# Stage 1 of a three-part layer: softmax kept in PSUM, its one-hot mask in PSUM, and other orders of instructions

### What is the reference?

```python
x = x + xattn(layernorm(x), ctx)     # ctx: 128 x 257 x 256
x = x + attn(layernorm(x))           # gate, state scan over 32 tokens, layernorm with gamma and beta
x = x + ffn(layernorm(x))            # 256 -> 1024, squared relu, -> 256
...
def xattn(encoder_hc, decoder_hq):   # w1, w2, w3: thirds of w_sim
    Sim = (encoder_hc @ w1)[:, :, None] + (decoder_hq @ w2)[:, None, :] \
        + einsum('bid,bjd->bij', encoder_hc * w3, decoder_hq) + b_sim[0]
    A = softmax(Sim, axis=2)
    hq_hat = einsum('bij,bjd->bid', A, decoder_hq)
    Batt = softmax(max(Sim, axis=2), axis=1)
    hc_bar = einsum('bi,bid->bd', Batt, encoder_hc)[:, None, :]
    hc_hat = broadcast_to(hc_bar, encoder_hc.shape)
    feats = concatenate([encoder_hc, hq_hat, encoder_hc * hq_hat, encoder_hc * hc_hat], axis=-1)
    return feats @ W_qv + b_qv
...
def attn(x):                         # only its start lies in the loop below
    gate = sigmoid(einsum('bld,ed->ble', x, Wg) + bg)
    xg = x * gate
    ...
```

### What does the change do?

The exponentials stay in the bank of the scores (PSUM), and VectorE scales them from there into `prob` in SBUF; the scores of the next group therefore wait for that scaling and not for the exponentials. The mask is copied once into a free corner of another PSUM bank and read there. The rest are other orders: ScalarE does all three exponentials before it copies the next group's `hc`, and weighs `hc` and takes the tanh last; VectorE makes `hcqT` ahead of `zT_lo`, the three small operations of the second softmax ahead of `hq_lo`, and `gated` in the next step; GpSimd swaps two pairs.

```diff
+            own_ps = feat_ps[:, 500:500 + NB]
...
 # TensorE, score(g)
                     at_least(pe, neg_max_ready, g)
-                    at_least(pe, exp_done, g)
+                    at_least(pe, prob_ready, g)
...
 # ScalarE, end of step(g)
-                    if g + 1 < GROUPS:
-                        copy_hc(g + 1)
                     if has_a:
-
                         at_least(act, neg_max_ready, g + 1)
                         at_least(act, scored, g + 1)
-                        at_least(act, prob_turned, g - 1)
-                        at_least(act, hq_ready, g - 1)
                         at_least(act, row_rec_ready, g)
-                        act.activation(prob[p][:, :], score_ps[:, 0:J], ACT.Exp, bias=neg_max[:, 0:1],
+                        act.activation(score_ps[:, 0:J], score_ps[:, 0:J], ACT.Exp, bias=neg_max[:, 0:1],
                                        accum_out=row_sum[:, 0:1]).then_inc(exp_done, 1)
-                    if g + 1 < GROUPS:
-                        weigh_hc(g + 1)
-                    if has_a:
                         at_least(act, neg_top_ready, g + 1)
...
-                    if has_c:
-                        tanh_gate(g - 2)
+                    if g + 1 < GROUPS:
+                        copy_hc(g + 1)
                     if has_a:
...
                         act.copy(hc_hi[:, :, :], hc_probT[p][:, 0, :, :]).then_inc(hc_hi_ready, 1)
+                    if g + 1 < GROUPS:
+                        weigh_hc(g + 1)
+                    if has_c:
+                        tanh_gate(g - 2)
...
 # GpSimd, step(g): rstd1 of group g+1 now behind the copy of the last context column,
 # and add_bqv(g + 1) now ahead of the addition of beta
...
 # VectorE
+                def gate(g):
+                    at_least(dve, tanh_done, g + 1)
+                    at_least(dve, gated_stored[g % 2], 16 * ((g - 2) // 2 + 1))
+                    dve.scalar_tensor_tensor(out=gated[g % 2][:, :], in0=gate_th, scalar=1.0, in1=z[:, :],
+                                             op0=ALU.add, op1=ALU.mult).then_inc(gated_ready, 1)
...
 # step(g): right behind layer_norm1(g + 1); nmr2 is now made after hbT
+                    if 3 <= g <= GROUPS:
+                        gate(g - 3)
...
 # behind neg_max: hcqT, then zT_lo (before: zT_lo, then hcqT);
 # then best, bestT, neg_top, and only then hq_lo (before: hq_lo first)
...
                     if has_a:
                         at_least(dve, exp_done, g + 1)
                         at_least(dve, prob_ready, g)
+                        at_least(dve, prob_turned, g - 1)
+                        at_least(dve, hq_ready, g - 1)
                         dve.reciprocal(row_rec[:, :], row_sum[:, :]).then_inc(row_rec_ready, 1)
                         at_least(dve, row_rec_ready, g + 1)
-                        dve.tensor_scalar(prob[p][:, :], prob[p][:, :], row_rec[:, 0:1], None, ALU.mult
+                        dve.tensor_scalar(prob[p][:, :], score_ps[:, 0:J], row_rec[:, 0:1], None, ALU.mult
                                           ).then_inc(prob_ready, 1)
...
-                        dve.tensor_scalar(pick[:, :], own_batch[:, :], top_e[:, 0:1], top_rec[:, 0:1],
+                        dve.tensor_scalar(pick[:, :], own_ps, top_e[:, 0:1], top_rec[:, 0:1],
                                           ALU.mult, ALU.mult).then_inc(pick_ready, 1)
-                    if has_c:
-
-                        at_least(dve, tanh_done, g - 1)
-                        at_least(dve, gated_stored[p], 16 * ((g - 4) // 2 + 1))
-                        dve.scalar_tensor_tensor(out=gated[p][:, :], in0=gate_th, scalar=1.0, in1=z[:, :],
-                                                 op0=ALU.add, op1=ALU.mult).then_inc(gated_ready, 1)
+                    if g >= GROUPS:
+                        gate(g - 2)
...
 # once, ahead of the first step
+                dve.wait_ge(masks_made, 2)
+                dve.tensor_copy(own_ps, own_batch[:, :]).then_inc(masks_made, 1)
```

More of the change, by code:

```diff
@@ L895, in scan_block @@
                     if n == 2:
-                        pe.wait_ge(exp_done, GROUPS)
+                        pe.wait_ge(prob_ready, GROUPS)
                         pe.wait_ge(neg_max_ready, GROUPS)
@@ L1202, in step @@
                         inverse_deviation(rstd2[:, :], ve2[:, :], ve2_done, rstd2_done, g - 1)
-                    if g + 1 < GROUPS:
-                        at_least(pool, hc_ready, g + 1)
-                        inverse_deviation(rstd1[:, :], ve1[:, :], ve1_done, rstd1_done, g + 2)
                     if has_a:
@@ L1212, in step @@
                                          ).then_inc(end_placed, 1)
+                    if g + 1 < GROUPS:
+                        at_least(pool, hc_ready, g + 1)
+                        inverse_deviation(rstd1[:, :], ve1[:, :], ve1_done, rstd1_done, g + 2)
                     if g == 1:
@@ L1236, in step @@
                         place_high(3, 0)
+                    if 1 <= g < GROUPS - 1:
+                        add_bqv(g + 1)
                     if has_c:
@@ L1240, in step @@
                         pool.tensor_tensor(r, r, beta_all[:, :], ALU.add).then_inc(beta_added, 1)
-                    if 1 <= g < GROUPS - 1:
-                        add_bqv(g + 1)
                     if has_b:
@@ L1404, in step @@
                         layer_norm1(g + 1)
+                    if 3 <= g <= GROUPS:
+                        gate(g - 3)
                     if g > 1 and state_at_end(g - 1) is not None:
                         state_sum(state_at_end(g - 1))
-                    if has_c:
-                        at_least(dve, rstd2_done, g - 1)
-                        at_least(dve, z_ready, g - 2)
-                        dve.tensor_scalar(nmr2[:, :], mv2[:, 0:1], rstd2[:, 0:1], -1.0, ALU.mult, ALU.mult).then_inc(nmr2_done, 1)
                     if has_b:
@@ L1419, in step @@
                                           ALU.mult).then_inc(hb_ready, 1)
+                    if has_c:
+                        at_least(dve, rstd2_done, g - 1)
+                        at_least(dve, z_ready, g - 2)
+                        dve.tensor_scalar(nmr2[:, :], mv2[:, 0:1], rstd2[:, 0:1], -1.0, ALU.mult, ALU.mult).then_inc(nmr2_done, 1)
                     if g + 1 < GROUPS:
@@ L1438, in step @@
                                           ).then_inc(neg_max_ready, 1)
[L1439 to L1443, removed]
                     if has_b:
@@ L1450, in step @@
                         dve.tensor_tensor(hcqT[:, :, :], turned, hc_probT[o][:, 0, :, :], ALU.mult).then_inc(hcqT_ready, 1)
+                    if has_c:
+                        at_least(dve, zT_hi_ready, g - 1)
+                        at_least(dve, gate_summed, g - 2)
+                        dve.tensor_tensor(zT_lo[:, :, :], gate_ps[:, 256:256 + D].rearrange("p (k t) -> p k t", k=KD),
+                                          zT_hi[:, :, :].bitcast(F32), ALU.subtract).then_inc(zT_lo_ready, 1)
                     if g == 1:
@@ L1453, in step @@
                         dve.tensor_tensor(wqv_lo, wqv_raw, wqv_hi.bitcast(F32), ALU.subtract).then_inc(wqv_lo_ready, 1)
[L1454 to L1458, removed]
                     if has_a:
@@ L1469, in step @@
                                           ).then_inc(neg_top_ready, 1)
+                    if has_b:
+                        at_least(dve, hq_hi_ready, g)
+                        low_rank_in(g)
+                        at_least(dve, projected, g - 1)
+                        dve.tensor_tensor(hq_lo[:, :, :], turned, hq_hi[:, :, :].bitcast(F32), ALU.subtract).then_inc(hq_lo_ready, 1)
                     if g == 1:
@@ L1500, in step @@
                         at_least(dve, pooled, g)
-                        dve.tensor_scalar(pick[:, :], own_batch[:, :], top_e[:, 0:1], top_rec[:, 0:1],
+                        dve.tensor_scalar(pick[:, :], own_ps, top_e[:, 0:1], top_rec[:, 0:1],
                                           ALU.mult, ALU.mult).then_inc(pick_ready, 1)
-                    if has_c:
-                        at_least(dve, tanh_done, g - 1)
-                        at_least(dve, gated_stored[p], 16 * ((g - 4) // 2 + 1))
-                        dve.scalar_tensor_tensor(out=gated[p][:, :], in0=gate_th, scalar=1.0, in1=z[:, :],
-                                                 op0=ALU.add, op1=ALU.mult).then_inc(gated_ready, 1)
+                    if g >= GROUPS:
+                        gate(g - 2)
                 layer_norm1(0)
+                dve.wait_ge(masks_made, 2)
+                dve.tensor_copy(own_ps, own_batch[:, :]).then_inc(masks_made, 1)
                 normalise1(0)
                 dot1(0)
-                dve.wait_ge(masks_made, 2)
+                dve.wait_ge(masks_made, 3)
                 for g in range(GROUPS + 2):
```

### What does the profiler show before the change?

One profiled execution on the slowest core, in us unless ns is written; L12 is line 12 of the kernel. 1 busy time (PEld: TensorE's weight loads), 2 busy tenths in 40 slices (PEclk: granted clock), 3 DMA queues, 4 the chain that ended last, 5 costly groups with the idle time before them and its releaser, 6 DMA issues. The chain is left out here.

```text
span 556.3 us, 13689 instructions
## 1 busy us (share of the span) xinstructions
PE 491.6 (88%) x4374; PEld 407.2 (73%) x4374; DVE 438.6 (79%) x1193; ACT 357.1 (64%) x885; POOL 344.6 (62%) x448
## 2 busy tenths in 40 slices
PE   3788888889999999899989979895699999999996
PEld 2576666767777777777877767685488888888885
DVE  2479987897889899889888997767469888987744
ACT  3656555665676676666766756663587688768753
POOL 2467666674665675656656654721388788878653
PEclk9999998998999999999999999897899999999998
DMA  7833343663664663653744634866410332031102
GB/s 245 257 130 129 115 134 120 201 167 123 158 194 122 164 182 112 203 149 109 219 129 139 186 115 142 158 121 223 127 26 1 76 78 72 4 78 39 38 1 75
DMA packets 77973, 70.39 MB, mean 127 GB/s; under 512 B 40000, under 2 KB 60752, under 8 KB 77392
## 3 DMA queue, kind: packets, MB, share of 16 engines
q1 hardware_dynamic: 77904, 69.54, 43.4%
HBM read 56.87 MB, written 12.65 MB: 125 GB/s over the span
## 5 line engine op out<-in xcount | busy, mean ns | idle before, releaser
L1737 POOL TENSOR_TENSOR sq_lo<-scan_x,sq_hi 128x512 fp32r<-128x512 f32 x63 | 82.7, 1312 | 33.5 <-ACT sq_hi L1709 33.5
L976 ACT COPY ctxT<-turn_ps 128x512 f32<-128x512 f32 x128 | 69.2, 590 | 53.0 <-PE turn_ps L733 53.0
L1161 POOL TENSOR_TENSOR rstd<-ve,neg_half 128x1 f32<-128x1 f32 x64 | 35.3, 551 | 68.1 <-DVE ve L1402 50.1
L1779 DVE SCALAR_TENSOR_TENSOR scan_x<-fc_ps,relu 128x512 f32<-128x512 f32 x64 | 43.8, 685 | 26.4 <-ACT relu L1701 25.9
L1701 ACT ACTIVATE relu<-fc_ps,fc_square 128x512 f32<-128x512 f32 x64 | 43.8, 685 | 31.3 <-PE fc_ps L1635 31.1
L733 PE MATMUL turn_ps<-ident,ctxn 128*128 128x128 f32 x352 | 50.5, 291 | 3.9 <-ACT ctxT L976 2.5
L1631 PE MATMUL fc_ps<-xn_hi,fc_T 128*128 128x512 f32 x128 | 52.4, 410 | 1.7 <-DVE scan_x L1779 1.7
L1631 PE MATMUL fc_ps<-xn_lo,fc_T 128*128 128x512 f32 x128 | 51.4, 402 | 0.0
L1167 POOL TENSOR_TENSOR proj_in<-proj_in,below 128x512 f32<-128x512 f32 x31 | 47.6, 1537 | 2.0 <-DVE below L1337 2.0
L733 PEld LDWEIGHTS turn_ps<-ident,ctxn 128*128 128x128 f32 x352 | 43.6, 151 | 4.7 <-ACT ctxT L976 2.9
L1648 PEld LDWEIGHTS proj_ps<-proj_T,sq_hi 128*128 128x128 f32 x252 | 38.4, 189 | 5.1
(11 more groups left out here) (231 smaller groups left out, 1504.3 us busy)
## 6 DMA issues: line engine op xcount, KB each, us to landing
ctxn<-in_ctx SPq DMA_DIRECT2D x22, 1024.0 KB, 5.4
toeplitz<-in_ctx SPq DMA_DIRECT2D x10, 1024.0 KB, 5.4
resid<-in_x SPq DMA_DIRECT2D x32, 128.0 KB, 5.2
ctx_end<-in_ctx SPq DMA_DIRECT2D x32, 128.0 KB
gated_tokens<-gated SPq DMA_DIRECT2D x32, 128.0 KB, 5.8
scan_x<-gated_tokens SPq DMA_DIRECT2D x60, 64.0 KB, 4.5
out<-resid SPq DMA_DIRECT2D x7, 512.0 KB, 3.3
scan_quarters<-scan_x SPq DMA_DIRECT2D x3, 1024.0 KB, 4.8
```

The lines of the kernel that those rows point to most:

```text
L976: act.copy(ctxT[:, b, :, 0:J - 1], turn_ps[b % 2][:, :].rearrange("p (k j) -> p k j", k=KD)).then_inc(ctxT_copied, 1)
L1161: pool.tensor_tensor(dst, src, neg_half[:, 0:1], ALU.pow).then_inc(made, 1)
L1737: pool.tensor_tensor(sq_lo[:, m, :], sq[m % SQ], sq_hi[:, m, :].bitcast(F32), ALU.subtract).then_inc(sq_lo_done, 1)
L1779: dve.scalar_tensor_tensor(out=sq[m % SQ], in0=fc_ps[m % 2][:, :], scalar=0.0, in1=relu[m % 2], op0=ALU.max, op1=ALU.mult).then_inc(sq_don ...
```

### What were the times without the change?

| | before |
|---|---|
| median of three runs | 558.31 us |
| the profiled execution's own time | 558.48 us |
| its span in the profile | 556.3 us |
| PE (TensorE matmul) busy | 491.6 us, 88% |
| DVE (VectorE) busy | 438.6 us, 79% |
| ACT (ScalarE) busy | 357.1 us, 64% |
| POOL (GpSimd) busy | 344.6 us, 62% |
| granted TensorE clock, mean | 0.976 |

### What happened to the run time?

Faster: a run takes 7.6% less time than it did.

The kernel after the change takes 514.91 us (median of four runs, 514.83 to 515.85), the kernel before it 557.81 us: the ratio is 0.924, 95% interval 0.920 to 0.928, or 42.9 us. The forecast of 540 us promised 18 us, less than half of that; the best end of its range, 530 us, promised 28.

A forecast was written before the change was run, and what follows sets the result against it. The prediction took TensorE to set the pace, idle mostly for VectorE's last work: 0.65 us in some 30 steps, up to 20 us, less 2 us for new waits, so 558.3 - 18 = 540 us, range 530 to 550.

The forecast's parts named there:

- The reading of the two long operations: VectorE's scaling of prob (1315 ns) and pick (668 ns): the excess over about 420 and 250 ns is waiting for GpSimd.
- TensorE sets the pace: Steady part of stage 1: TensorE, busy 46.37 and 46.11 of 50 us, sets the step of 10.45 us.
- the size of TensorE's waiting: Before the turn of prob and the pooling with pick: TensorE waits 0.65 us a step for VectorE, up to 20 us.
- new waits: Allowance of 2 us for waits the change might add, place not named, taken off the up to 20 us gained.
- What VectorE would save on the two operations: Scaling prob and making pick from PSUM: VectorE gets back 0.9 + 0.4 = 1.3 us a step.
- the bound: Stage 1 with all TensorE idle time gone, 0.79 us in each of 30 steps: 534 us, TensorE's own work remaining.
- The feared loss: ScalarE's hc copy and weighing behind exponentials: TensorE waits 0.9 us more a step, 27 us lost, 565 us; slower: chance 0.04.

### Why was the prediction right in its mechanism and wrong in its size?

**The main cause.** Before the change TensorE waited at three places of each step for the end of VectorE's order, scaling prob, pick and the addition to the residual behind them (prob is the scaled softmax of the scores, pick the 128x4 mask times the second softmax), and VectorE was late there mainly because prob and pick, from SBUF to SBUF, waited for GpSimd's work in SBUF. With their operands in PSUM they do not: 1315 to 487 ns and 668 to 281 ns. Those operands alone, with every order as before, took the kernel from 557.7 to 530.9 us, 26.5 of the 42.4 us by the ratios; the new orders alone took it to 543.0 us, 14.7 of them.

**The reading of the two long operations was right.** It said that the excess over some 420 and 250 ns was waiting for GpSimd. With GpSimd's product cut from 512 columns to 16 (which leaves the state recurrence out) and prob and pick untouched in SBUF, prob took 378 ns, pick 289, and the kernel 527.4 us. In the trace before, prob takes between 356 and 2203 ns in its 32 executions; after, between 485 and 490. Five of the 32 ran free of GpSimd and took 0.36 us each; the other 27 all ended 0.15 or 0.16 us after the end of a GpSimd operation. Six of them sat through two in a row, the product and the clearing of a tile behind it, as here (before; start, duration, engine and line):

```profile
63.62 1.51 POOL L1167 TENSOR_TENSOR proj_in<-proj_in,below 128x512 f32<-128x512 f32 x1 [0.65 <-DVE below L1337]
...
63.98 2.20 DVE L1494 TENSOR_SCALAR prob<-prob,row_rec 128x257 f32<-128x257 f32 x1
...
65.07 0.96 POOL L1185 MEMSET toeplitz<- 128x1024 f32 x1
```

The Trainium skill ("SBUF — State Buffer", Who interferes with whom) describes the pair of ports that VectorE and GpSimd share as an exclusive lock held for the whole instruction, where the second one blocks fully. This trace agrees in that prob ended only behind GpSimd's operation, 27 times of 27; that it ended 0.15 us behind it, where it takes 0.36 us by itself, the trace does not explain. Which of the conditions that the page sets brought VectorE under the lock, no run here shows.

**That TensorE sets the pace was right.** A cut of 0.52 us from VectorE's step at another place, its sum in the state recurrence, gained 2.3 us in all, where 0.52 x 31 would be 16. What counts of VectorE is when the results come that TensorE waits for.

**The step that failed is the size of TensorE's waiting.** The prediction took 0.65 us a step from two rows of the waits, 6.0 us for prob and 6.5 for pick in 200 us; with some 30 steps, less 2 us for new waits, that made 18 us and 540 us, where 42.9 us were measured. What VectorE would save on the two operations it had nearly right, 1.3 us a step against (1315 - 487) + (668 - 281) = 1215 ns, but it held that TensorE waits for only half of that. By the starts of TensorE's instructions the loss was 1.33 us: 0.45 before the turn of prob, 0.54 before the pooling with pick, and 0.34 before the products of hc, which the prediction did not see at all. Two things hid it:

- A wait of up to 0.17 us ahead of the turn of prob does not show as idle time of the matmuls. Eight turns of a context are printed as 1.04 us busy, while the next matmul starts 0.87 us after the first of them when nothing holds it (213.36 and 214.23 after the change). That difference counted as work, and so did the one at the pooling (the turn of prob is printed as 0.38 us, the pooling starts 0.22 us after it: 214.23 and 214.45). The Trainium skill ("Perfetto Trace Analysis", Per-instruction lifecycle) says that the end of a matmul in a profile is estimated from its size and not observed; the 1.04 against 0.87 us agree with that. The rows of TensorE's weight loads (PEld), in the same view of before as those two, hold nearly the whole loss, 10.8 + 10.7 + 3.5 = 25.0 us in 200 us, or 25.0/19.1 = 1.31 us a step; the prediction did not use them:

```profile
PEld side_ps L768 <- DVE prob L1494: 10.8, 19, 1.3
PEld feat_ps L784 <- DVE pick L1501: 10.7, 18, 0.8
...
PEld qv_ps L744 <- issue: 3.5, 18, 0.2
```

- The third wait was for VectorE's addition to the residual, which reads the bank that the products of hc write next. The trace put its visible part down to "issue", 0.20 us in the step shown, the third of these rows. Ahead of the addition stood prob, pick and gated in VectorE's order. With PSUM operands already in place, gated moved from there into the next step gained another 6.9 us and brought these products from 0.73 to 0.46 us after the pooling.

**So the bound was wrong too.** It held that TensorE's own work remains and that 534 us is what is left with all idle time gone. TensorE's busy time was no floor: over the 20 steps before it was 189.8 us (100.35 to 307.29 us), 9.49 a step, over the 21 after 188.3 us (103.78 to 295.96), 8.97, for the same matmuls. Of these 0.52 us the clock can be at most 0.1 (its mean was 0.99 before, 1.00 after); the rest had been waits counted as work.

**The first steps were taken for steady ones.** The prediction gave each of some 30 steps the same wait. From first turn of a context to first turn, the first seven steps took 83.2 us before and 68.2 after, 2.1 us each against 1.2 later. In three of them prob took 2.1 to 2.2 us, behind GpSimd's product and the clearing of a tile. In the window from 50 to 100 us the mean granted clock, between its levels of 1.2 and 2.4 GHz, was 0.93 before and 1.00 after, which can be at most 0.07 x 50 = 3.5 of the 15.0 us. Their exact shares no run here separates. Behind the loop about 3 us were given back: from the last turn of prob to the end of the span it was 205.7 us before and 208.6 after.

**The feared loss did not come.** The prediction named as the way to 565 us that ScalarE copies and weighs hc only behind the exponentials, and that TensorE would wait 0.9 us a step for it. That cost TensorE little: the part of the step behind the second turn of a context went from 6.70 to 6.83 us.

**What stays open.** With the operands in PSUM and gated in the next step, and all other orders as before, the kernel takes 525.8 us. The last 9 us (0.9402 to 0.924) belong to the remaining orders of ScalarE, VectorE and GpSimd together, which were not taken apart.

### What carries over to other kernels?

To see what a late engine costs TensorE, measure from start to start between instructions that are always there, and compare with the spacing of the same instructions where nothing holds them; the idle rows of the matmuls showed half of the loss here, those of the weight loads nearly all of it. When a small VectorE operation from SBUF to SBUF is much longer than its size, and its length varies between executions, look at what GpSimd does beside it, and try the operand in PSUM if the bank is free until then. Shorten what stands at the end of an engine's order ahead of a wait of the critical engine: 0.52 us elsewhere on the same engine was worth 2.3 us, and moving a 0.41 us operation out of that end was worth 6 to 7.

### What did the runs show of the hardware that was not expected?

- The faster source was the slower one in use: unhindered, scaling 128x257 took 356 ns from SBUF at the least and 487 from PSUM, yet from SBUF it averaged 1315 beside GpSimd.
- An operation of 4 columns waits too: pick took 288 ns at the least and 849 at the most from SBUF, and 280 to 285 from PSUM.
- Of the two only VectorE waited: GpSimd's product took 1541 ns before, with the scaling of prob held up beside it, and 1551 after.
